# Experts in aligned runs of four first and four second products, with the gate's turns placed between the runs

**Profile.** How to read it: one execution, slowest core, us unless ns; L and a number is a source line. 1 busy time by engine, 2 the same in 40 slices (tenths; PEclk the granted TensorE clock), 3 DMA queues, 4 the chain that set the end, 5 groups by cost and what they waited for, 6 DMA issues and landing times.

```text
span 212.1 us, 3338 instructions
## 1 busy us (share of the span) xinstructions
PE 189.9 (90%) x1087; PEld 104.2 (49%) x1087; DVE 129.5 (61%) x392; ACT 119.9 (57%) x236; POOL 63.3 (30%) x84
## 2 busy tenths in 40 slices
PE   6989899699969999999999499999769999999961
PEld 6544385487736646464565165345214544443410
DVE  4299778666683646576556944873982385533451
ACT  0378583455475776575765553574934587465620
POOL 3000004024079400720070207039622315234531
PEclk9999999999999999999999888899997999999997
DMA  4234156000000000000000077019200194177101
GB/s 116 60 74 81 17 156 126 0 3 2 0 3 0 0 3 0 3 0 3 0 0 2 5 152 143 2 41 217 39 3 0 40 208 88 40 156 138 36 3 36
DMA packets 17027, 10.58 MB, mean 50 GB/s; under 512 B 11380, under 2 KB 16628, under 8 KB 17010
## 3 DMA queue, kind: packets, MB, share of 16 engines
q1 hardware_dynamic: 16530, 10.34, 23.0%
q10 hardware_dynamic: 480, 0.03, 0.2%
HBM read 9.51 MB, written 0.86 MB: 49 GB/s over the span
## 4 chain that ended last, share of the span: by engine, by line
PE 75%; DVE 13%; ACT 4%; issue 4%; POOL 1%; POOLq 0%; DVEq 0%; ACTq 0%
PE ps L1314 14%; PE ps L1322 9%; PE ps L1239 9%; PE ps L1212 8%; PE ps L1224 7%; PE ps L1044 5%; PE ps L1009 3%; PE ps L1096 3%; DVE ts L669 3%; PE ps L1273 2%; PE ps L1099 2%; PE ps L1155 2%; PE ps L1178 2%; PE ps L1330 2%; PE ps L1265 1%
## 5 line engine op out<-in xcount | busy, mean ns | idle before, releaser
L990 ACT ACTIVATE ts<-ps,b1s 128x378 f32<-128x378 f32 x64 | 33.1, 577 | 27.9 <-PE ps L1314 27.7
L669 DVE CUSTOM_DVE_ANT_0 ts<-ps,hankel 126x742 f32<-126x742 f32 x24 | 22.3, 930 | 25.3 <-PE ps L1212 25.2
L1314 PE MATMUL ps<-nS,w1s 64*128 64x378 f32 x128 | 36.4, 535 | 0.0
L935 ACT ACTIVATE xT<-ts,nmax 126x742 f32<-126x742 f32 x24 | 21.8, 910 | 13.9 <-DVE nmax L669 13.7
L1322 PE MATMUL ps<-ts,w2s 128*64 128x378 f32 x128 | 24.9, 502 | 3.4 <-DVE kbuf L804 2.2
L1224 PE MATMUL ps<-ident,xT 126*126 126x126 f32 x144 | 20.7, 282 | 2.4 <-ACT pT L943 2.4
L943 ACT ACTIVATE pT<-ps 126x378 f32<-126x378 f32 x48 | 20.6, 479 | 3.7 <-PE ps L1224 3.5
L1314 PEld LDWEIGHTS ps<-nS,w1s 64*128 64x128 f32 x128 | 14.7, 194 | 15.4 <-issue 6.2
L1239 PE MATMUL ps<-pT,vals 126*64 126x378 f32 x96 | 21.1, 560 | 1.1 <-DVE vals L610 1.1
L1212 PE MATMUL ps<-kS,qk 64*126 64x372 f32 x96 | 21.7, 523 | 0.3
L1224 PEld LDWEIGHTS ps<-ident,xT 126*126 126x126 f32 x144 | 16.0, 143 | 11.9 <-ACT xT L935 6.6
(11 more groups left out here) (170 smaller groups left out, 303.1 us busy)
## 6 DMA issues: line engine op xcount, KB each, us to landing
gb<-gate_rows SPq DMA_DIRECT2D x8, 378.0 KB, 6.0
qk<-gate_rows SPq DMA_DIRECT2D x8, 378.0 KB, 6.2
xT<-in_x_columns SPq DMA_DIRECT2D x2, 375.0 KB, 3.6
hankel<-table_ext SPq DMA_DIRECT2D x1, 675.3 KB
xr<-in_x SPq DMA_DIRECT2D x4, 157.5 KB
out<-h SPq DMA_DIRECT2D x4, 157.5 KB
w1s<-in_L_ffn_W SPq DMA_DIRECT2D x2, 256.0 KB
w2s<-in_L_ffn_W SPq DMA_DIRECT2D x1, 256.0 KB
```

What stands on the lines that cost most here:

```text
L669: nc.vector.tensor_tensor_reduce(out=sc[:, i % 2, :].rearrange("p (h m) -> p h m", h=2), in0=s, in1=bias, scale=-1.0, scalar=BIG, op0=ALU. ...
L935: nc.scalar.activation(pr[:, i % 2, 0:NW], sc[:, i % 2, :], ACT.Exp, bias=nmax[:, i % 2:i % 2 + 1], scale=-1.0, accum_out=rsum[:, i:i + 1] ...
L990: nc.scalar.activation(ge[:, k % RG, :], ps[:, k % 4, 0:HALF], ACT.Gelu, bias=b1s[:, k % E:k % E + 1]).then_inc(gelu_done, 1)
L1314: mm(ps[:, k % 4, 0:HALF], w1s[rows, e, :], nS[rows, b, HALF * hf:HALF * hf + HALF], start=True, stop=True).then_inc(up_mm, 1)
```

**Timings so far.**

| what | before |
| --- | --- |
| time, median of 3 runs | 213.84 us (212.36 to 214.07) |
| the profiled execution: time, span | 213.98 us, 212.1 us |
| granted clock of TensorE, mean | 0.969 |
| TensorE busy (PE) | 189.9 us, 90% |
| VectorE (DVE) | 129.5 us, 61% |
| ScalarE (ACT) | 119.9 us, 57% |
| GpSimd (POOL) | 63.3 us, 30% |
| chain that ended last | PE 75%, DVE 13%, ACT 4%, issue 4% |
| first products, line 1314 | 36.4 us busy, 128 instructions |
| second products, line 1322 | 24.9 us busy, 128 instructions, 3.4 us idle before them |

**Task.**

```python
logits = xf @ gate_w + gate_b
probs = softmax(logits)
top2_vals, top2_idx = top_k(probs, 2)
cw = zeros((N, 8)).at[rows, top2_idx].add(top2_vals)
for e in range(8):
    h = gelu(xf @ W1[e] + b1[e])          # 64 -> 128
    y = h @ W2[e] + b2[e]                 # 128 -> 64
    acc = acc + cw[:, e, None] * y
# the tower returns h + acc, after h + attention(layernorm(h)) before it
```

**Patch.**

`LAG` becomes 7, so that the turns of second products come behind the steps 7, 11, 15, ... and the steps between are 4 to 7, 8 to 11, ... TensorE gets a second place for slots, behind the second products of a step (`x(7.5)` and the like). The turns of TensorE that stood within a run of first products (slots 7, 9, 24, and `y_rows`, whose steps `k % 8 == 7` now close a run) now stand at its end or behind the second products; the last product with the values moves from ahead of the stage to step 3. VectorE's, ScalarE's and GpSimd's slots move with them, and `y_down` comes two steps later in VectorE's stream, behind a `gated`.

```diff
--- before.py
+++ after.py
@@ -37,7 +37,7 @@
 GT = 3
 NG = B * NT // GT
 QE = E // 2
-LAG, TURN = 6, 4
+LAG, TURN = 7, 4
 
 
 def at_least(eng, sem, value):
@@ -218,16 +218,16 @@
 
 
 
-        PE_POST = by_slot((15.5, 16, 16.5, 19.5), (21, 21.5, 22.5) + x(3), x(7, 9, 11, 18), x(22, 24, 27, 34))
-
-        ACT_POST = by_slot((16, 16, 18, 20), (21, 22, 23) + x(4), x(8, 10, 13, 19), x(23, 25, 29, 35))
-
-        DVE_POST = by_slot((9,) * 3 + (11,) * 5 + (13,) + (17,) * 4 + (18,) * 6 + (19,) * 7,
+        PE_POST = by_slot((15.5, 16, 16.5, 20.5), (21, 21.5, 22.5) + x(3), x(7.5, 11, 11.5, 23), x(27.5, 31, 31.5, 39.5))
+
+        ACT_POST = by_slot((16, 16, 18, 21), (21, 22, 23) + x(4), x(8, 11, 15, 23), x(28, 31, 35, 40))
+
+        DVE_POST = by_slot((9,) * 3 + (11,) * 5 + (13,) + (17,) * 4 + (19,) * 7 + (20,) * 6,
                            (15,) * 3 + (18,) * 5 + (20,) + (23,) * 10 + x(0) * 7,
-                           (22,) * 3 + x(1) * 5 + x(4) + x(12) * 3 + x(13) * 5 + x(14) * 5 + x(15) * 4,
-                           x(5) * 3 + x(12) * 5 + x(16) + x(28) * 3 + x(29) * 5 + x(30) * 5 + x(31) * 4)
-
-        POOL_POST = by_slot((9, 12), (15, 19), (22,) + x(2), x(5, 13))
+                           (22,) * 3 + x(0) * 5 + x(4) + x(14) * 8 + x(18) * 5 + x(20) * 4,
+                           x(8) * 3 + x(22) * 5 + x(26) + x(34) * 4 + x(36) * 3 + x(38) * 10)
+
+        POOL_POST = by_slot((9, 12), (15, 19), (22,) + x(2), x(15, 23))
 
         SECOND = {1: "rows", 2: "keys", 3: "queries"}
         HALVES = {n: n - 4 for n in range(4, 16)}
@@ -815,17 +815,17 @@
                 dve.wait_ge(y_even, n + 1)
                 nc.vector.tensor_tensor(yo[:, b, tiles, :], y[:, 1, :, :], yo[:, b, tiles, :], ALU.add).then_inc(y_sum, 1)
 
-            for k in range(KC + LAG + 2):
+            for k in range(KC + LAG + 3):
                 if k == 1:
                     attention_out(NG - 2)
-                if k == 4:
+                if k == 7:
                     attention_out(NG - 1)
                 for b, part in DVE_POST.get(S0 + k, ()):
                     post(b, part)
-                if k >= LAG and k % 2 == 0 and k < KC + LAG:
+                if LAG <= k < KC + LAG and (k - LAG) % 2 == 0:
                     gated((k - LAG) // 2)
-                if k % E == E - 1 and k > E:
-                    y_down(k // E - 1)
+                if k % E == 1 and k > 2 * E:
+                    y_down(k // E - 2)
 
         @block.scalar
         def _(act):
@@ -981,7 +981,7 @@
                     post(b, part)
 
             for k in range(KC):
-                if k == 1:
+                if k == 4:
                     sums_out(NG - 1)
                 for b, part in ACT_POST.get(S0 + k, ()):
                     post(b, part)
@@ -1330,8 +1330,6 @@
                     ins = tp(ps[0:P, 6, 128 * t:128 * t + 128], yg[n % 2][:, 0, P * t:P * t + P], ident[:, :])
                 ins.then_inc(yT_mm, 1)
 
-            values(NG - 1, 0, 1, 2)
-            values_rows(NG - 2)
             pe.wait_ge(s_max, B * NT)
             for k in range(KC + LAG + 2):
                 if k % (2 * E) == 0 and k < KC:
@@ -1341,6 +1339,9 @@
                 if k < KC:
                     up(k)
                 if k == 3:
+                    values_rows(NG - 2)
+                    values(NG - 1, 0, 1, 2)
+                if k == 7:
                     values_rows(NG - 1)
                 for b, step in PE_POST.get(S0 + k, ()):
                     post(b, step)
@@ -1349,6 +1350,8 @@
                         down(m)
                 if k % E == E - 1 and k > E:
                     y_rows(k // E - 1)
+                for b, step in PE_POST.get(S0 + k + 0.5, ()):
+                    post(b, step)
 
 
 # ---- launch: one core; inputs laid out as the program takes them ----
```

**Estimate beforehand.** The prediction took TensorE's own stream to bound the expert stage almost everywhere. Its terms, 6.6 + 2.7 + 0.6 + 1.3 - 2.0 + 0.9 = 10.1 us, taken from 213.84 us gave 203.7 us, range 200.8 to 208.0.

**After the run.** Change in run time: -4.8%.

| what | before | after |
| --- | --- | --- |
| time, median of 4 runs | 213.28 us (212.36 to 214.07) | 203.19 us (200.92 to 203.71) |
| ratio, 95% interval | | 0.9517 (0.9473 to 0.9560) |
| profiled execution: time, span | 213.98 us, 212.1 us | 203.71 us, 201.9 us |
| TensorE busy | 189.9 us | 181.7 us |
| first products, line 1314, busy | 36.4 us | 27.9 us |

The time is 10.1 us lower. All ratios are of fast executions; of all that were timed one was slow, 211.13 us of the kernel before with the slots of batch 0 alone, which counts in its median of 208.45 us and not in its ratio.

The account below looks back on a forecast made before the run.

Parts of the forecast that it names:

- Whole runs of four first products: Expert stage, TensorE: about eight cuts of runs go, 0.82 us each, all on the chain; 6.6 us won.
- VectorE's crowded stretch: Routing of batch 2: waits of 1.18 and 1.55 us for gating go, 2.7 us, plus 0.6 us of clock behind them.
- The end of the stage: VectorE gates pair 29 before adding half batch 6's sum, so the three gathers start earlier; 1.3 us won.
- ScalarE's table loads: Expert stage: loads of 1.28 us, twice per exponential, delay Gelu and next first products; 1 us lost per batch, two batches.
- The start of the stage: Start of the expert stage: 0.9 us won, set against the charge for table loads.
- The rival, gates that arrive late: Gates of batches 2 and 3 each stall gating and second products over 6 us, clock falling: 216.5 us; slower by over 1%, 0.03.

**Why the total was right and its parts were not.**

The kernel was forecast at 203.7 us and took 203.19 us, ratio 0.9517 (0.9473 to 0.9560). That the sum came out so near is luck: a term that it lacked (3.1 us, ahead of the expert stage) stands against terms that were too large. For the expert stage alone 10.1 us were forecast, and the traces give it 7.1 us. Differences between kernels are from here on those of their ratios to the kernel before, which was timed beside each, times 213 us; each is uncertain by 1.3 to 1.6 us, and a difference of two medians can be up to 0.8 us off it.

The main cause of the lower time is that TensorE's stream, which sets the end for most of the span (65% of the chain of waits after, 75% before), lost work and waits at three places, each of which was undone alone. With the six transpositions of half-batch sums put back inside the runs of first products, the kernel took 204.99 us (2.5 us more than after). With VectorE's routing and normalization slots of batches 2 and 3 as dense as before, it took 205.62 us (2.9 us more). With the slots of batch 0's routing and gates put back, it took 206.06 us (2.9 us more). If the three add, which no run tested, that is 8.3 of the 10.3 us by ratio, uncertain by some 3 us; the rest (two runs cut by the transpositions of the normalized rows, a lone first product, the start and the end of the stage) was not run alone.

- **Whole runs of four first products, forecast 6.6 us at 0.82 us a cut.** The mechanism is right: neighbours use the two halves of the rows and run side by side, a pair in 0.91 us against 0.90 us for one alone, and line 1314 fell from 36.4 to 27.9 us busy. The Trainium skill, "TensorEngine Tiling (Array Packing)", section "Key Properties", says the same of tiles, that different ones can load weights and multiply in parallel; the trace agrees. The step that failed is that every cut lies on the chain with its whole 0.82 us: six cuts should cost 4.9 us and cost 2.5. A denser TensorE meets waits for Gelu and for VectorE sooner; putting the cuts back shrank three such waits by 1.5 us and brought a new one of 0.39 us. In the traces the lower clock behind the longest wait for Gelu was absent too with the cuts back: eight second products took 1.49 us and not 2.28, 1.4 us over that stretch by estimate. Whether the cuts kept the clock up or chance did is open.
- **VectorE's crowded stretch, forecast 2.7 us of waits and 0.6 us of clock.** Right in kind: both waits for gating, 1.18 and 1.55 us, are gone, and 2.9 us were lost when the old density was put back. The size is less sure. The 2.9 us are net of two waits of 1.04 and 1.09 us that stand in the kernel after only; with the 1.0 us charged for the first of them the forecast is 2.3 us net. The waits that the old density made in the new stream were 2.55 and 1.08 us, longer than the old ones. Of the clock's share, 2.77 us is a row of the timeline, where a run at full speed is 1.54 us and not 1.47, so up to 1.2 us could come back and not 1.3.
- **The end of the stage, forecast 1.3 us.** From the transposition of half batch 6 to that of half batch 7 it was 4.97 us before and is 4.13 us after, 0.84 us. The first gather starts earlier, as forecast; the second then waits 0.41 us, since VectorE now adds the sum of half batch 6 ahead of gating pair 30.
- **ScalarE's table loads, charged 2.0 us.** The mechanism appeared as named: two waits of 1.04 and 1.52 us for Gelu, each behind two table loads of 1.28 us. Replacing the exponential of batches 2 and 3 by a Gelu, which takes the loads away and gives other gates for the same work, made the kernel 3.1 us faster (199.44 us), so the charge was about a third too small; waits of 0.68 and 1.75 us for VectorE's last routing part came in place of the two for Gelu. The lone fourth product and the lower clock behind the second wait had been left out. For each switch of tables the Trainium skill, "ScalarE: Activation LUTs", section "What ACT_TABLE_LOAD costs", states some 1283 ns for the load and a drain of some 1380 ns. The load agrees. No drain shows beside it here: from the first load to the next Gelu 2.84 us pass, with both loads and the exponential of 0.24 us in them, and the first load starts as soon as the Gelu ahead of it ends (145.60 and 145.62 us).
- **The start of the stage, forecast 0.9 us.** From the start of the last products with the values to the first second product it was 9.5 us before (130.38 to 139.87 us) and is 9.3 us after (127.32 to 136.57 us), with eight first products in it and not seven. Both lie partly at a lower clock, and no run isolates it.
- **What was missed: batch 0.** The prediction priced only the expert stage. The diff also moves TensorE's turn for the gates of batch 0 from slot 19.5 to 20.5, where VectorE's result is nearly there. Its wait fell from 2.74 to 0.31 us, and the eight products that stood behind it took 1.49 us and not 2.57; a new wait of 0.90 us takes some back. In the traces 3.06 us are won by the start of batch 1's logits. On the kernel before, this edit alone brought 4.5 us (208.45 us, ratio 0.9787, 0.9728 to 0.9846), and undone alone on the kernel after it cost 2.9 us. The edit also moves VectorE's work on the next scores ahead of its last routing parts; no run tells this from the moved turn of TensorE. The wait for line 764 stood in the trace of the kernel before, at 120 us.
- **The rival, gates that arrive late.** No wait for a transfer of the gates shows in TensorE's or VectorE's waits of the kernel after. It did not come.

**What to carry to other kernels.**

When a diff touches a table of slots, take every changed entry and look up the wait that stands at its old place; the entries outside the stage that the change is about can carry as much as a part inside it (2.9 us here, against 2.5 and 2.9). On an engine that works in program order, a turn that waits for another engine belongs behind the work that does not depend on it: moved past 3.2 us of such work, together with VectorE's parts, it was worth 2.9 to 4.5 us here. Price work that is taken out of a bound engine's stream as an upper limit, since waits for the next engines take a share of it (2.5 of 4.9 us were left here).

**What the runs showed of the hardware.**

The granted clock moved between executions of the same stream. In the kernel after, TensorE ran from 127.3 to about 132 us at a lower clock. With the exponential of batches 2 and 3 replaced by a Gelu, which leaves the stream the same up to there, it did not. These are the clock rows of the two pages, that of the kernel after first; each digit is a fortieth of the span.

```profile
PEclk9999999999799999999999999699999999699997
```

```profile
PEclk9999999999999999999999999999999999999996
```

The first row has another fall, and no wait of TensorE stands ahead of it: from 53 to 56 us the granted clock was 0.50, the lower of the two levels (1.2 GHz), though TensorE was busy without a gap from 45 us on. Six transpositions of line 1224 took 1.52 us there and 0.87 us in the other kernel.

The granted clock of the four timed executions of the kernel after was 0.969, 0.983, 0.994 and 0.983, and their times 203.71, 203.09, 200.92 and 203.28 us: the one with the highest clock is 2.8 us faster than the one with the lowest. A stretch at a lower clock with no large wait ahead of it can cost little: where it was absent, waits of 0.49 and 1.01 us for VectorE stood in the next turns (lines 1249 and 1265 at 134.4 and 137.4 us), which the slower TensorE had covered. Behind waits of 2.74 us (line 764, in two traces) and of 2.55 us (gating, in two traces, in one with a further 1.08 us for a gather) the clock fell each time, and the 1.5 us of work behind them took 2.6 to 2.9 us, so such a wait cost more than its own length. Behind a wait of 1.75 us, in the kernel with the Gelu in the exponential's place, it did not fall: the next four first products took 1.54 us.
